# Moving the clearing of three scatter tables beside the sorted groups, and making chunk one-hots a group ahead in six buffers

## The edit

Tables: GpSimd no longer clears the `accum` tables in the head. SyncE writes zeros to them from the loop of the sorted stage, one DMA of 384 rows (196,608 bytes) every other group, to the three tables in turn, 47 for each table; the tables grow to 47 x 384 rows.

Chunks: the one-hots get six buffers in place of two, and VectorE makes those of the next group's chunks (`c + 1`) in each step. SyncE's chunk loads stand one step earlier in its queue (`c - 2` in place of `c - 3`); the six chunk buffers stay, so a load still waits for the product of the chunk six before it. TensorE multiplies the first chunk behind the merging product in place of ahead of `filter_out`, and the second behind `pick_rows`. VectorE's sums move later by half a step to a step.

```diff
--- before.py
+++ after.py
@@ -44,8 +44,7 @@
 UNROLL = 6
 SECTION_SLOTS = 3
 NODE_SLOTS = 4
-CLEAR_BEFORE = 6
-ZERO_ROWS = 10
+ZERO_ROWS = 3
 PARTS = 3
 MERGED_SLOTS = 3
 EPS = 1e-5
@@ -58,11 +57,11 @@
 CHUNKS = SORTED + REAL_BLOCKS
 CHUNKS_PER_GROUP = 3
 SLOT_ROW = 132
-CHUNK_BUFS, ONE_HOTS, SUMS = 6, 2, 6
+CHUNK_BUFS, ONE_HOTS, SUMS = 6, 6, 6
 GROUPS_OF_EIGHT = P // LOW
 assert SPARE >= ATOMS and SECTIONS % 2 == 0
 assert 0 <= TILES - REAL_TILES < TILES_PER_GROUP
-assert SORTED % UNROLL == 0 and SORTED_TILES % P == 0 and SORTED_EDGES < EDGES and BLOCKS * P > SPARE + P
+assert SORTED % UNROLL == 0 and UNROLL == 2 * CHAINS and (SORTED // UNROLL - 1) * ZERO_ROWS * P >= ROWS and SORTED_TILES % P == 0 and SORTED_EDGES < EDGES and BLOCKS * P > SPARE + P
 assert CHUNKS_PER_GROUP * UNROLL % CHUNK_BUFS == 0 and CHUNKS <= CHUNKS_PER_GROUP * (GROUPS - SORTED + 1)
 assert UNROLL * TILES_PER_GROUP % CHAINS == 0 and UNROLL % (2 * SECTION_SLOTS) == 0 and UNROLL % MERGED_SLOTS == 0
 
@@ -93,7 +92,8 @@
         counts_dram = nc.dram_tensor("counts_dram", [HIGH, P, LOW], f32).ap()
         slots = nc.dram_tensor("slots", [SORTED_EDGES + GROUP, SLOT_ROW], f32).ap()
         block_sums = nc.dram_tensor("block_sums", [CHUNKS * P, FEAT], f32).ap()
-        accum = [nc.dram_tensor(f"accum{q}", [ROWS, FEAT], f32).ap() for q in range(CHAINS)]
+        CLEARS = SORTED // UNROLL - 1
+        accum = [nc.dram_tensor(f"accum{q}", [CLEARS * ZERO_ROWS * P, FEAT], f32).ap() for q in range(CHAINS)]
 
 
         w_in_sb = sb("w_in_sb", [P, FEAT], f32)
@@ -112,7 +112,7 @@
         diag_sb = sb("diag_sb", [P, LOW], f32)
         ones_f = sb("ones_f", [P, P], f32)
 
-        ARENA = 14992
+        ARENA = 17040
         arena = sb("arena", [P, ARENA], f32)
         head_arena = sb("head_arena", [P, 6144], f32)
         h_arena = sb("h_arena", [P, NODE_SLOTS * 4 * PARTS * FEAT // 2], f32)
@@ -179,9 +179,9 @@
             "p (s q f) -> p s q f", s=2, q=TILES_PER_GROUP)
         chunk = arena[:, tail_of + 3072:tail_of + 6240].rearrange(
             "p (s t f) -> p s t f", s=CHUNK_BUFS, t=TILES_PER_GROUP)
-        one_hot = arena[:, tail_of + 6240:tail_of + 7264].rearrange(
+        one_hot = arena[:, tail_of + 6240:tail_of + 9312].rearrange(
             "p (s t f) -> p s t f", s=ONE_HOTS, t=TILES_PER_GROUP)
-        ring = arena[:, tail_of + 7264:tail_of + 8848].rearrange(
+        ring = arena[:, tail_of + 9312:tail_of + 10896].rearrange(
             "p (s q f) -> p s q f", s=MERGED_SLOTS, q=TILES_PER_GROUP)
         acc_in = arena[:, tail_of:tail_of + 8192].rearrange("p (s q e) -> p s q e", s=NODE_SLOTS, q=CHAINS + 1)
 
@@ -448,14 +448,23 @@
                 sp.nop(nofuse=True)
                 sp.dma_start(block_sums[ds(k * P, P), :], sums[:, slot, :]).then_inc(sum_stored[slot], 16)
 
+            def clear(i, c):
+                if not isinstance(i, int) and loop_sorted[0] and c % 2 == 0:
+                    sp.dma_start(accum[c // 2][ds((i - 1) * (ZERO_ROWS * P), ZERO_ROWS * P), :].rearrange(
+                        "(p r) f -> p (r f)", r=ZERO_ROWS), zero_rows[:, :, :].rearrange("p r f -> p (r f)")).then_inc(
+                        zeroed[c // 2], 16)
+
+            sp.wait_ge(zero_set, 1)
+
             def load_all(windows):
                 def step(i, c):
                     if exists(i, c) and c % 2 == 0:
                         load_section(i, c, windows)
+                    clear(i, c)
                     if isinstance(i, int) and group(i, c) == SORTED:
                         sp.wait_ge(table_dve, TABLE_STEPS)
                     for r in range(CHUNKS_PER_GROUP):
-                        load_chunk(i, c - 3, r)
+                        load_chunk(i, c - 2, r)
                     for r in range(CHUNKS_PER_GROUP):
                         store_sum(i, c - 5, r)
                 over_edges(sp, step, 0, 7)
@@ -537,18 +546,6 @@
             pool.wait_ge(ring_clear, 1)
             pool.dma_start(slots[SORTED_EDGES:SORTED_EDGES + GROUP, :].rearrange("(p t) f -> p (t f)", t=TILES_PER_GROUP),
                            ring[:, 0, :, :].rearrange("p t f -> p (t f)")).then_inc(pad_out, 16)
-            rows_each = ROWS // P
-            pool.wait_ge(zero_set, 1)
-
-            def clear_first(pieces):
-                for n in pieces:
-                    q, r = n % CHAINS, n // CHAINS * ZERO_ROWS
-                    if n >= 2:
-                        pool.wait_ge(zeroed[(n - 2) % CHAINS], ((n - 2) // CHAINS + 1) * 16)
-                    pool.dma_start(accum[q].rearrange("(p r) f -> p r f", r=rows_each)[:, r:r + ZERO_ROWS, :],
-                                   zero_rows[:, :, :]).then_inc(zeroed[q], 16)
-
-            clear_first(range(CLEAR_BEFORE))
             pool.wait_ge(count_dve, COUNT_STEPS)
             pool.dma_start(counts_dram.rearrange("a (i g) b -> (a i) (g b)", i=LOW), picked_sum).then_inc(count_out, 16)
             pool.wait_ge(count_out, 16)
@@ -570,7 +567,6 @@
             pool.wait_ge(base_out, 32)
             pool.dma_start(span_row[:, :], span_dram).then_inc(base_in, 16)
             pool.dma_start(base_lane[:, :], base_dram.to_broadcast([P, SECTIONS])).then_inc(base_in, 16)
-            clear_first(range(CLEAR_BEFORE, CHAINS * (rows_each // ZERO_ROWS)))
             pool.wait_ge(prep_done, PREP_STEPS)
             for slot in range(NODE_SLOTS):
                 pool.wait_ge(h_stored[slot], dmas_in_all(slot))
@@ -605,7 +601,7 @@
                         pool.wait_ge(added[k], chain_scatters(i, c, q) * 16)
                         pool.nop(nofuse=True)
                     else:
-                        pool.wait_ge(zeroed[k], 16 * (ROWS // P // ZERO_ROWS))
+                        pool.wait_ge(zeroed[k], 16 * CLEARS)
                     nc.gpsimd.indirect_dma_start(
                         out=accum[k],
                         out_offset=bass.IndirectOffsetOnAxis(
@@ -786,11 +782,11 @@
             def edge_step(windows):
                 def step(i, c):
                     filter_in(i, c + 1)
-                    add_chunk(i, c, 0)
                     filter_out(i, c)
                     merge(i, c - 1)
+                    add_chunk(i, c, 0)
+                    pick_rows(i, c + 1, windows)
                     add_chunk(i, c, 1)
-                    pick_rows(i, c + 1, windows)
                     add_chunk(i, c, 2)
                     table_step(i, c)
                 return step
@@ -1202,8 +1198,8 @@
                     return
                 k, slot = chunk_of(i, c, r), turn(c, r, CHUNK_BUFS)
                 dve.wait_ge(chunk_loaded[slot], (turns(i, c, r, CHUNK_BUFS) + 1) * 16)
-                if needed(k - 1):
-                    dve.wait_ge(chunk_mm, k - 1)
+                if needed(k - ONE_HOTS + 1):
+                    dve.wait_ge(chunk_mm, k - ONE_HOTS + 1)
                 nc.vector.scalar_tensor_tensor(
                     out=one_hot[:, turn(c, r, ONE_HOTS), :, :],
                     in0=chunk[:, slot, :, FEAT].unsqueeze(2).to_broadcast([P, TILES_PER_GROUP, P]),
@@ -1289,19 +1285,19 @@
                                         ALU.add).then_inc(idx_done, 1)
 
             def edge_step(i, c):
-                sum_step(i, c - 1, 2)
-                hot_step(i, c, 0)
+                sum_step(i, c - 1, 1)
+                hot_step(i, c + 1, 0)
                 rank_step(i, c + 1, 0)
                 pick_step(i, c + 2)
                 rank_step(i, c + 1, 1)
+                sum_step(i, c - 1, 2)
                 same_step(i, c)
-                hot_step(i, c, 1)
-                sum_step(i, c, 0)
                 msg_step(i, c)
                 rank_step(i, c + 1, 2)
+                hot_step(i, c + 1, 1)
                 idx_step(i, c - 1)
-                hot_step(i, c, 2)
-                sum_step(i, c, 1)
+                sum_step(i, c, 0)
+                hot_step(i, c + 1, 2)
                 ssp_step(i, c + 1)
                 rank_step(i, c + 1, 3)
                 slot_step(i, c + 1)
```

## The program it belongs to

```python
def ssp(x):
    return jax.nn.softplus(x) - jnp.log(2.0).astype(x.dtype)
h = x @ W_in                                            # 12500 x 128
Wij = ssp(f_ij[:, 0, :] @ W_f1 + b_f1) @ W_f2 + b_f2    # 212500 x 128, from 20 inputs each
x_ij = h[dst] * Wij * f_ij_cutoff
agg = jax.ops.segment_sum(x_ij, src, num_segments=12500)
out = ssp(agg @ W_o1 + b_o1) @ W_o2 + b_o2
return _layernorm(x + out)
```

## Where the time went without the edit

| | before |
|---|---|
| median of 3 runs | 2870.31 us (2867.75 to 2871.97) |
| profiled execution: its time, its span | 2878.01 us, 2876.1 us |
| TensorE busy | 2020.1 us (70%) |
| VectorE busy | 1988.2 us (69%) |
| ScalarE busy | 1518.2 us (53%) |
| GpSimd busy | 2060.4 us (72%) |
| clears of `accum` from `zero_rows` | 30 DMAs of 640.0 KB |
| chunk loads, chunk sum stores | 386 of 264.0 KB, 386 of 64.0 KB |
| placing DMAs of the sorted stage, line 586 | 1152, mean 984 ns on GpSimd |
| adding DMAs of the chunk stage, line 609 | 509, mean 1631 ns on GpSimd |

### One profiled run, no edit

How to read it: one execution, slowest core, us unless ns; L and a number is a source line. 1 busy time by engine, 2 the same in 40 slices (tenths; PEclk the granted TensorE clock), 3 DMA queues, 4 the chain that set the end, 5 groups by cost and what they waited for, 6 DMA issues and landing times. The chain is left out here.

```text
span 2876.1 us, 67953 instructions
## 1 busy us (share of the span) xinstructions
PE 2020.1 (70%) x14207; PEld 1547.9 (54%) x14438; DVE 1988.2 (69%) x6665; ACT 1518.2 (53%) x3629; POOL 2060.4 (72%) x1768
## 2 busy tenths in 40 slices
PE   4567766676656666667665788888888888888454
PEld 4444444444444444444443677777777777777233
DVE  5577777777777777777777676667666666667455
ACT  2466666666666666666666444444444444443365
POOL 3277777777777777777777678878887787778332
PEclk8698899888998998998899899999999999999676
DMA  9833333333333333333333699899999999999565
GB/s 301 326 98 95 97 97 96 96 96 96 96 95 96 96 95 96 96 95 96 96 96 100 158 203 202 193 202 197 202 199 192 203 192 199 193 200 188 177 203 171
DMA packets 333492, 433.24 MB, mean 151 GB/s; under 512 B 53914, under 2 KB 196034, under 8 KB 333142
## 3 DMA queue, kind: packets, MB, share of 16 engines
q1 hardware_dynamic: 216166, 295.01, 36.8%
q0 software_dynamic: 115328, 132.33, 21.3%
q10 hardware_dynamic: 1856, 4.61, 0.5%
HBM read 258.15 MB, written 173.58 MB: 150 GB/s over the span
## 5 line engine op out<-in xcount | busy, mean ns | idle before, releaser
L586 POOL DMA_INDIRECT slots<-arena,row_idx x1152 | 1133.0, 984 | 352.8 <-issue 311.3
L609 POOL DMA_INDIRECT accum<-arena,row_idx x509 | 830.0, 1631 | 223.4 <-issue 143.0
L743 PE MATMUL ps<-h_win,y_arena 128*128 128x128 bf16 x4992 | 388.5, 234 | 331.7 <-ACT arena L932 328.8
L781 PE MATMUL ps<-arena 128*128 128x128 f32 x3088 | 447.2, 289 | 152.7 <-DVE arena L1207 150.9
L781 PEld LDWEIGHTS ps<-arena 128*128 128x128 f32 x3088 | 386.4, 197 | 278.0 <-DVE arena L1207 248.3
L743 PEld LDWEIGHTS ps<-h_win,y_arena 128*128 128x128 bf16 x4992 | 332.6, 105 | 377.6 <-DVE y_arena L1134 297.9
L755 PE MATMUL ps<-w_f_sb,arena 128*128 128x128 f32 x3328 | 466.4, 286 | 82.6 <-DVE arena L1157 68.7
L720 PE MATMUL ps<-rbf_in,w_f_sb 128*128 128x512 f32 x832 | 512.0, 701 | 9.2 <-DMA rbf_in<-rbf_t 9.2
L932 ACT ACTIVATE arena<-ps,cut_sb 128x128 f32<-128x128 f32 x1664 | 475.6, 369 | 66.1 <-PE ps L743 66.1
L755 PEld LDWEIGHTS ps<-w_f_sb,arena 128*128 128x128 f32 x3328 | 475.0, 205 | 43.0 <-issue 26.2
L1186 DVE SCALAR_TENSOR_TENSOR rank_all<-ramp_sb,hi_f,next_slot 128x104 f32<-128x104 f32 x1152 | 368.7, 320 | 30.9 <-DVE row_idx L1198 24.8
(11 more groups left out here) (130 smaller groups left out, 1767.1 us busy)
## 6 DMA issues: line engine op xcount, KB each, us to landing
arena<-slots SPq DMA_DIRECT2D x386, 264.0 KB
head_arena<-dst SPq DMA_DIRECT2D x208, 256.0 KB
block_sums<-h_arena SPq DMA_DIRECT2D x386, 64.0 KB
h_win<-h_parts SPq DMA_DIRECT2D x208, 96.0 KB
accum<-zero_rows POOLq DMA_DIRECT2D x30, 640.0 KB, 6.7
arena<-accum SPq DMA_DIRECT2D x75, 256.0 KB, 3.0
slots<-arena,row_idx POOLq DMA_INDIRECT x1152
rbf_in<-rbf_t SPq DMA_DIRECT2D x208, 84.0 KB
```

What stands on the lines that cost most here:

```text
L586: nc.gpsimd.indirect_dma_start(out=slots, out_offset=bass.IndirectOffsetOnAxis(ap=row_idx[:, c % MERGED_SLOTS, q:q + 1].bitcast(u32), axis=0),
L609: nc.gpsimd.indirect_dma_start(out=accum[k], out_offset=bass.IndirectOffsetOnAxis(ap=row_idx[:, c % MERGED_SLOTS, q:q + 1].bitcast(u32), a ...
L743: last = nc.tensor.matmul(ps_h[:, q * FEAT:(q + 1) * FEAT], lhs, rhs, start=(t == 0), stop=(t == PARTS - 1))
L781: last = nc.tensor.matmul(ps_c[:, turn(c, r, 2), 0:FEAT], one_hot[:, turn(c, r, ONE_HOTS), t, :], chunk[:, turn(c, r, CHUNK_BUFS), t, 0:FEAT],
```

## On the chip

New time over old: 1.0059, so slower.

| | before | after |
|---|---|---|
| median of 5 runs on one chip | 2870.31 us (2867.11 to 2871.97) | 2886.53 us (2883.27 to 2890.75) |
| profiled execution: its time, its span | 2878.01 us, 2876.1 us | 2887.83 us, 2885.9 us |
| first placing DMA of GpSimd | 130.5 us | 109.4 us |
| from the first to the last placing (sorted stage) | 1482.7 us | 1481.9 us |
| from the last placing to the first add | 13.0 us | 16.5 us |

The changed kernel is slower: the ratio is 1.0059, with a 95% interval of 1.0044 to 1.0073. Stage times are differences of the starts of GpSimd's DMAs in the two traces. They account for the two spans: -21.1 - 0.8 + 3.5 + 27.8 + 0.6 = +10.0 against +9.8 us. The head gave back 21 us, the clears cost nothing where they went, and the chunk stage lost 28 us.

A forecast was written before the change was run, and what follows sets the result against it. The prediction took DMA to bound the head and GpSimd to pace the sorted stage and limit the chunk stage's gain. Its terms, 45 - 3 + 38 = 80 us off 2870, gave 2790 us, range 2750 to 2828.

The forecast's parts named there:

- the strongest way to the other side: Chunk stage: with six buffers VectorE stalls for loads and adds slow, losing 128 us, for 2956 us; chance of slower 0.06.
- the new order removes TensorE's wait for one-hots: Chunk stage: TensorE's wait for one-hots, 1.2 us a group, goes with the new order; 0.3 us a group taken as gain.
- The room in the chunk stage: Chunk stage: at most 0.5 of 8.26 us a group can go before GpSimd bounds; 0.3 us taken, 38 us over 128 groups.
- The head's term: Head, bound by DMA: without the 30 clears, 60 us at 325 GB/s, 45 us are saved.
- The term of the sorted stage: Sorted stage, paced by GpSimd: it moves whole with the earlier first placing; the clears cost 3 us there.

## Looking back

### Why the prediction was wrong

The kernel was forecast 80 us faster, from a head shorter by 45 us, clears that cost 3 us in the sorted stage, and a chunk stage shorter by 38 us. It became 16 us slower by the medians (ratio 1.0059).

**The main cause: one-hots a group earlier, with the same six chunk buffers.** A chunk load may go out only when the product of the chunk six before it is done, and now has to land a group earlier. The sum of the prediction put these late loads at nothing. In the changed kernel VectorE waited 210 of 880 us for chunk loads (63 of 900 before), SyncE 100 us for products (none before), and behind VectorE's one-hot ScalarE's copy and GpSimd's adds came late (an add with the idle time ahead of it took 2.108 us, 2.045 before), so that the chunk stage took 1067.6 us in place of 1039.8. With nine buffers and nothing else altered VectorE's wait for loads is 0.0 us, the stage 1017.8 us, and the kernel faster than the one before (ratio 0.9905, 0.9887 to 0.9924). With the one-hots back in their own group, their loads a step later again and the new order of products and sums kept, the loss is gone too (0.9939). TensorE's mean granted clock, as a share of full speed, went the same way, 0.95 before, 0.91 in the changed kernel and 0.96 with nine buffers; its own share in the 28 us was not separated. The prediction named the late loads as the strongest way to the other side; it gave a slower kernel a chance of 0.06, and priced this way, with slower adds, at 128 us where the stage lost 28.

**The step "the new order removes TensorE's wait for one-hots" was true and worth nothing.** The wait of 1.2 us a group went from the list, and a wait of the same length took its place, 136.5 of 880 us for VectorE's sums, which now stand later in VectorE's queue. Even with nine buffers, where the stage shortens, TensorE waits 138 us. Of the 1.2 us the prediction took 0.3 as won: an idle stretch on an engine that isn't the pace.

**The room in the chunk stage was mis-sized.** From 8.26 us a group and GpSimd's 7.7 us of busy and issue time the prediction took 0.5 us as the room there is, and 0.3 us, 38 us in all, as won. But 47 of the 900 us were GpSimd's adds waiting for their own earlier adds, most of which stay (37 of 880 us with nine buffers); only 13 us of the 900, 0.12 us a group, were waits for ScalarE or VectorE. That is 15 us over 128 groups. The changed kernel with nine buffers came out with a chunk stage 11 us shorter than the kernel with only the clears moved, run on the same chip, and hardly by that room: there GpSimd waited for ScalarE just 3.2 of 880 us. The adds themselves were a little shorter (1611 ns against 1630) and waited less for each other (37.0 us against 47.5). With nine buffers GpSimd's adds, their issue and their own waits fill the whole stage.

**A second queue stood at nearly the same height, and the prediction didn't look at it.** In the kernel before, SyncE had no wait for a semaphore in the whole stretch: it went through its queue without a stop, 49.5 us on average for each turn of six groups, and GpSimd's 24 adds with their idle time made 49.1 us (24 x 2.045). With the adds turned into plain writes, so that GpSimd waited 203 of 780 us, the kernel before gained only 31 us in the stage, with SyncE still never waiting at 8.1 us a group; with the stores of the chunk sums taken off SyncE, GpSimd filled the stage and the kernel was slower (1.0064). Relief of either queue alone wins little. With the adds as plain writes and the changed kernel at nine buffers, whose SyncE needs 7.5 us a group, the stage took 932.6 us.

**The head's term was mis-sized, 45 us against 21.** It was reckoned from bytes: 19.7 MB at the head's 325 GB/s. But the first product of the batches of `h` starts at 30.3 us with the clears and at 29.5 us without them, behind the counting of edges, so that the five clears issued up to there were worth 0.8 us. Seventeen clears ran beside the batches; without them the 25 batches fell from 73 to 60 us and not by the 30 us that 10.2 MB fewer make at their 344 GB/s, since TensorE still waits 29 of the 60 us for the batches' own loads and ScalarE 8.5 us for their stores, and the DMA engines, busy 0.81 of the time in place of 0.96, moved only 254 GB/s. The mean granted clock in the batches rose too (0.79 against 0.66); its share was not separated. The rest of the way to the first placing fell from 27 to 20 us. 0.8 + 13.8 + 6.5 makes the 21 us. The last clears themselves held the first placing by little: VectorE's product of the messages that it needs was done 3.5 us ahead of it with the clears and 1.0 us without.

**The term of the sorted stage was right.** The prediction let the whole stage move with the first placing and charged 3 us for the clears. They went there for nothing: 1482.7 us before, 1481.9 us after, with GpSimd as busy as ever and the DMA share at 0.38 in place of 0.32. With the clears alone moved the kernel was faster (0.9950, 0.9932 to 0.9968), by 9 to 19 us where the head gave 20 in its trace.

### What to carry to other kernels

Making an operand earlier needs its inputs earlier: with a ring of buffers, count how many steps lie between the release of a slot and the first reader of its next content, and lengthen the ring by what the reader moved. Ask of a stage which queue never waits for anybody, the issuing ones included, before an idle engine is given back its time; where two such queues are of a height, relieving one shows little. Bytes removed from a stage can be worth much less than their transfer time, here 21 of 60 us: ask which of them ran beside a step that waited for something else, and what the transfers that are left still make the stage wait for.

### What the runs showed of the hardware that was not expected

At the turn of SyncE's loop of the chunk stage four of the kernels (before, the clears alone, the one-hots in their own group, plain writes in the kernel before) lose 3 to 4 us, and the same four show 78 to 80 packets of the DMA queue that the profile calls "instruction" from 1720 to 2500 us, 0.64 MB or about five packets of 8.2 KB a turn. In the other four kernels there are none or one, and the section loads of the kernel that has plain writes and nine buffers come at an even 14.6 to 15.6 us. The instruction queue in the stretch for the kernel before:

```profile
q14 instruction: 78, 0.64, 0.3%
```

In one turn of it, SyncE stood between two of its DMAs from 2057.8 to 2062.1 us; no packet of this queue falls between 2040 and 2056 us, four do between 2056 and 2070 us, and none between 2070 and 2080 us. So part of SyncE's pace in the kernel before looks like code fetched anew in each turn, and small edits made it come and go; what decides it was not tried. It is not what made the changed kernel slower, which shows one such packet, where the changed kernel with nine buffers shows none. The Trainium skill, "Advanced Engine Details and Errata", section ISA Cache, tells of a small instruction cache with only two lines; the fetches in each turn fit that, but no run here shows the cache itself.

The adds also cost more of the DMA engines than their bytes say: with plain writes of the same rows the DMA share of the chunk stage fell from 0.92 to 0.71 at the same 199 to 201 GB/s. GpSimd's queue from 1720 to 2500 us (packets, MB, share), in the kernel before and with plain writes, needs 4.5 times the packets for the same bytes:

```profile
q0 software_dynamic: 55157, 25.13, 31.9%
```

```profile
q0 software_dynamic: 12314, 25.26, 9.1%
```
